# Score matmuls of two heads on the two 64-partition halves, with q and k stacks kept per image pair

## What was changed

The 16 heads become 8 units of two. The even head's stack lies on partitions 0 to 47 (maximum rows 48, 49), the odd head's on 64 to 111 (112, 113). The score matmuls of a unit are issued alternately for the two heads, over 48 or 50 partitions each, four in a row, at even head numbers only; each of the two heads has a bank of its own. A stack buffer now holds a pair of images, half of the units per load of 12 transfers; a whole load carries two images. `xt`, `qkv` and `tok` of a pair move one step earlier, v is computed after q and k, all four `tok` of pair 1 lie ahead of step 0, and a pair's stacks are loaded one step ahead. The zero fill of `qs` goes, a fill of two further `vals` buffers comes, and the loads of images 4 and 5 are issued ahead of the first stores. The diff, cut:

```diff
-    MROW = 96
-    KSTACK = MROW + 2
+    KSTACK = SPLIT + 2
+    HALF = P // 2
+    UNITS = HEADS // 2
...
-    negmax = at("negmax", 17.375, [P, NT, HEADS], fp32)
+    negmax = at("negmax", 17.375, [P, NT, 2, UNITS], fp32)
...
+    vals_more = at("vals_more", 197.25, [P, 2, NT, HEADS * VW + 16], fp32)
...
-    qs = at("qs", 133.25, [P, 2, HEADS, N], fp32r)
-    ks = at("ks", 165.25, [P, 2, HEADS, N], fp32r)
+    qs = at("qs", 133.25, [P, 2, UNITS, COLS], fp32r)
+    ks = at("ks", 165.25, [P, 2, UNITS, COLS], fp32r)
...
-        QKV = [(0, 0), (1, 0), None, (0, 1), (1, 1), None]
+        QKV = [(0, 0), (1, 0), (0, 1), (1, 1), None, None]
         tok_turns(0)
         xt_turns(0)
         qkv_turns(0)
-        turns.extend([("tok", 1, 0), ("tok", 1, 1)])
+        tok_turns(1)
...
         def has_xt(s):
+            return s % 2 == 0 and s // 2 + 1 < PAIRS
+        def has_tok(s):
+            return s % 2 == 1 and (s + 3) // 2 < PAIRS
+        def has_load(s):
             return s % 2 == 1 and (s + 1) // 2 < PAIRS
-        def has_tok(s):
-            return s % 2 == 0 and s >= 2 and s // 2 + 1 < PAIRS
...
             def store_qk(p, i):
-                n = 4 * p + i
-                op, m = (i % 2, i // 2)
-                wait_read(eng, ("qkv", p, i + i // 2))
+                op, m = QKV[i]
+                wait_read(eng, ("qkv", p, i))
                 for part, src in enumerate((qk_h, qk_l)):
-                    eng.dma_start(qk_dram[p, op, part, m * P:(m + 1) * P, :], src[:, n % 2, :].bitcast(fp32)).then_inc(s_store[n % 2], 16)
-            def load_qk(b, half):
-                p = b // 2
-                for r in range(2):
-                    eng.wait_ge(s_store[r], 32 * (2 * p + half + 1))
-                if b >= 2:
-                    eng.wait_ge(s_p2, HEADS * (b - 2) + 8 * (half + 1))
+                    eng.dma_start(qk_dram[p, op, part, m * P:(m + 1) * P, :], src[:, op, :].bitcast(fp32)).then_inc(s_store[op], 16)
+            def load_qk(p, m):
+                r = p % 2
+                for op in range(2):
+                    eng.wait_ge(s_store[op], 32 * (KE * p + m + 1))
+                if p >= 2:
+                    eng.wait_ge(s_p2, HEADS * (2 * p - 3) + 8 * (m + 1))
                 else:
-                    eng.wait_ge(s_ones, 4)
-                cols = slice((b % 2) * N, (b % 2 + 1) * N)
+                    eng.wait_ge(s_ones, r + 1)
                 for dst, op, parts in ((qs, 0, (0, 1, 0)), (ks, 1, (0, 0, 1))):
                     for slot, part in enumerate(parts):
-                        src = qk_dram[p, op, part, half * P:(half + 1) * P, cols].rearrange("(h d) t -> d h t", d=D)
-                        eng.dma_start(dst[slot * D:(slot + 1) * D, b % 2, half * HPT:(half + 1) * HPT, :].bitcast(fp32), src)\
-                           .then_inc(s_load[b % 2][half], 16)
+                        for v in range(2):
+                            rows = HALF * v + slot * D
+                            src = qk_dram[p, op, part, m * P:(m + 1) * P, :].rearrange("(u v d) t -> v d u t", v=2, d=D)[v]
+                            eng.dma_start(dst[rows:rows + D, r, m * 4:(m + 1) * 4, :].bitcast(fp32), src).then_inc(s_load[r][m], 16)
 
             def pass_neg(b, half):
                 u = 2 * b + half
                 wait_read(eng, ("neg", b, half))
-                if b >= 2:
-                    eng.wait_ge(s_p2, HEADS * (b - 2) + 8 * (half + 1))
+                if b >= 4:
+                    eng.wait_ge(s_p2, HEADS * (b - 4) + 8 * (half + 1))
+                cols = slice((b % 2) * N, (b % 2 + 1) * N)
                 for part in range(2):
-                    eng.dma_start(qs[MROW + part:MROW + part + 1, b % 2, half * HPT:(half + 1) * HPT, :].bitcast(fp32),
-                                  negrow[part * HPT:(part + 1) * HPT, u % 2, :].bitcast(fp32)).then_inc(s_nld[half], 16)
+                    for v in range(2):
+                        row = HALF * v + SPLIT + part
+                        lo = part * HPT + v * 4
+                        eng.dma_start(qs[row:row + 1, (b // 2) % 2, half * 4:(half + 1) * 4, cols].bitcast(fp32),
+                                      negrow[lo:lo + 4, u % 2, :].bitcast(fp32)).then_inc(s_nld[half], 16)
 
...
+            load_x(4)
+            load_x(5)
             for i in range(4):
                 store_qk(0, i)
-            for half in range(2):
-                load_qk(0, half)
-            for half in range(2):
-                load_qk(1, half)
-            load_x(4)
-            load_x(5)
+            for m in range(KE):
+                load_qk(0, m)
             for s in range(B + 1):
                 if s >= 1:
                     pass_neg(s - 1, 1)
-                if s == 2:
+                if has_load(s):
+                    load_qk((s + 1) // 2, 1)
+                if s == 1:
                     load_x(6)
                     load_x(7)
                 if s == 5:
...
                     load_ffn(1, 0)
                     load_ffn(1, 1)
                 if has_xt(s):
-                    store_qk((s + 1) // 2, 0)
-                    store_qk((s + 1) // 2, 1)
+                    store_qk(s // 2 + 1, 0)
+                    store_qk(s // 2 + 1, 1)
                 if s < B:
                     pass_neg(s, 0)
                 if s == 5:
                     load_ffn(0, 3)
-                if 1 <= s and s + 1 < B:
-                    load_qk(s + 1, 0)
                 if has_xt(s):
-                    store_qk((s + 1) // 2, 2)
-                    store_qk((s + 1) // 2, 3)
-                if 1 <= s and s + 1 < B:
-                    load_qk(s + 1, 1)
+                    store_qk(s // 2 + 1, 2)
+                    store_qk(s // 2 + 1, 3)
+                    load_qk(s // 2 + 1, 0)
                 if s == 4:
...
-            for b in range(2):
-                eng.memset(qs[:, b].bitcast(fp32), 0.0).then_inc(s_ones, 1)
+            eng.wait_ge(s_fold, 3)
+            eng.memset(vals_more[:], 1.0).then_inc(s_zero, 1)
             for t in range(NT):
                 tok_rstd(1, t)
+            gray_image(4)
+            gray_image(5)
...
-                        eng.tensor_reduce(negmax[:, i % 2, i - i % 2:i - i % 2 + 2],
-                                          p1[n % 3][:, :].rearrange("p (h k) -> p h k", h=2), AX.X, ALU.max, negate=True).then_inc(s_max, 1)
+                        eng.tensor_reduce(negmax[:, :, i % 2, i // 2],
+                                          p1[n % 3][:, :].rearrange("p (t k) -> p t k", t=NT), AX.X, ALU.max, negate=True).then_inc(s_max, 1)
...
-            def scores_by_query(b, i):
-                n = HEADS * b + i
-                if i % 8 == 0:
-                    eng.wait_ge(s_load[b % 2][i // 8], 16 * 6 * (b // 2 + 1))
-                if n >= 3:
-                    eng.wait_ge(s_max, n - 2)
-                t = i % 2
-                for j in range(2):
-                    h = i - t + j
-                    ins = eng.matmul(p1[n % 3][:, j * N:(j + 1) * N], qs[0:MROW, b % 2, h, t * P:(t + 1) * P],
-                                     ks[0:MROW, b % 2, h, :], start=True, stop=True)
-                ins.then_inc(s_p1, 1)
-            def scores_by_key(b, h):
-                n = HEADS * b + h
-                if h % 8 == 0:
-                    eng.wait_ge(s_nld[h // 8], 32 * (b + 1))
-                if n >= 2:
-                    eng.wait_ge(s_exp, n - 1)
+            def scores_by_query(b, u):
+                r, c = (b // 2) % 2, (b % 2) * N
+                if u % 4 == 0:
+                    eng.wait_ge(s_load[r][u // 4], 16 * 12 * (b // 4 + 1))
                 for t in range(NT):
-                    ins = eng.matmul(p2[n % 2][:, t * N:(t + 1) * N], ks[0:KSTACK, b % 2, h, t * P:(t + 1) * P],
-                                     qs[0:KSTACK, b % 2, h, :], start=True, stop=True)
-                ins.then_inc(s_p2, 1)
+                    for v in range(2):
+                        n = HEADS * b + 2 * u + v
+                        if t == 0 and n >= 3:
+                            eng.wait_ge(s_max, n - 2)
+                        rows = slice(HALF * v, HALF * v + SPLIT)
+                        ins = eng.matmul(p1[n % 3][:, t * N:(t + 1) * N], qs[rows, r, u, c + t * P:c + (t + 1) * P],
+                                         ks[rows, r, u, c:c + N], start=True, stop=True)
+                        if t == NT - 1:
+                            ins.then_inc(s_p1, 1)
+            def scores_by_key(b, u):
+                r, c = (b // 2) % 2, (b % 2) * N
+                if u % 4 == 0:
+                    eng.wait_ge(s_nld[u // 4], 64 * (b + 1))
+                for t in range(NT):
+                    for v in range(2):
+                        n = HEADS * b + 2 * u + v
+                        if t == 0 and n >= 2:
+                            eng.wait_ge(s_exp, n - 1)
+                        rows = slice(HALF * v, HALF * v + KSTACK)
```

(124 more changed lines are left out.)

## What the kernel has to compute

```python
h = tok(x)                                # gray, 3x3 Scharr edges, |.| summed / 2: (8, 256, 256)
n = layernorm(h)
q = ((n @ Wq + bq) per head) @ Wp         # 16 heads of 16
k = ((n @ Wk + bk) per head) @ Wp
v = n @ Wv + bv
h = h + softmax(q @ k.T / sqrt(16)) @ v   # per image and head, 256 x 256 scores
g = layernorm(layernorm(h)) * gamma + beta   # 2nd layernorm is the block's own
h = h + h' + 0.5 * (silu(g @ w1 + b1) @ w2 + b2)   # h' = layernorm(h); w1, w2 dequantised from int32
```

## Baseline

| what | value |
|---|---|
| time, median of 2 runs (lowest to highest) | 405.38 us (401.52 to 409.25) |
| the profiled execution: its own time, its span | 409.63 us, 407.9 us |
| mean granted TensorE clock | 0.895 of full speed |
| busy: TensorE matmul, weight load | 330.3 us (81%), 267.7 us (66%) |
| busy: VectorE, ScalarE, GpSimd | 254.1 us (62%), 168.5 us (41%), 122.3 us (30%) |
| chain that ended last | PE 52%, DMA 15%, VectorE 12%, GpSimd 9% |
| matmuls that wait for `ks` loads, all banks | 22.6 us |

### Its profile

The page is one execution under the profiler, slowest core; times in us unless marked ns, Lnnn a source line. Parts: engine busy times, 40 slices in busy tenths (PEclk is TensorE's granted clock), DMA queues, the critical chain, the costliest instruction groups (busy, mean ns, idle before and its releaser), DMA issues.

```text
span 407.9 us, 6000 instructions
## 1 busy us (share of the span) xinstructions
PE 330.3 (81%) x2176; PEld 267.7 (66%) x2176; DVE 254.1 (62%) x510; ACT 168.5 (41%) x281; POOL 122.3 (30%) x134
## 2 busy tenths in 40 slices
PE   1564895728979899799899683989887499999996
PEld 1553674527857577678577561767656499999996
DVE  5965243839665587664886399754679787835321
ACT  1741220016544455444474261532758435444420
POOL 7923960008201129010110027102617331605000
PEclk9998698959989989999899696765999789999999
DMA  7460179960687752953948829540000000000001
GB/s 231 121 127 1 49 209 123 124 168 2 164 178 181 101 58 106 180 80 54 146 155 180 174 24 120 85 151 13 3 0 2 0 2 27 27 26 28 26 27 51
DMA packets 33719, 35.95 MB, mean 88 GB/s; under 512 B 5386, under 2 KB 28826, under 8 KB 33690
## 3 DMA queue, kind: packets, MB, share of 16 engines
q1 hardware_dynamic: 33528, 35.43, 43.3%
q10 hardware_dynamic: 162, 0.15, 0.1%
HBM read 24.81 MB, written 10.49 MB: 87 GB/s over the span
## 4 chain that ended last, share of the span: by engine, by line
PE 52%; DMA 15%; DVE 12%; POOL 9%; issue 5%; SPq 4%; ACT 3%; POOLq 0%; DVEq 0%; ACTq 0%
DMA ks<-qk_parts 11%; PE p2a L1027 6%; PE av L1109 6%; PE p2b L1027 6%; PE mib L1027 5%; PE mia L1027 5%; SPq L333 4%; DVE negmax L817 3%; PE p1b L1027 3%; PE p2a L1093 3%; PE p1a L1027 3%; PE p1c L1027 3%; DMA qk_parts<-qk_l 2%; DMA qs<-negrow 2%; PE p2b L1093 2%
## 5 line engine op out<-in xcount | busy, mean ns | idle before, releaser
L955 ACT ACTIVATE probs<-p2a 128x512 f32<-128x512 f32 x64 | 38.2, 597 | 51.5 <-PE p2a L1093 50.7
L955 ACT ACTIVATE probs<-p2b 128x512 f32<-128x512 f32 x64 | 38.1, 596 | 27.3 <-PE p2b L1093 26.5
L817 DVE TENSOR_REDUCE negmax<-p1c 128x2 f32<-128x512 f32 x42 | 28.7, 683 | 28.6 <-PE p1c L1082 28.6
L817 DVE TENSOR_REDUCE negmax<-p1a 128x2 f32<-128x512 f32 x43 | 29.3, 682 | 25.3 <-PE p1a L1082 25.1
L1109 PE MATMUL av<-probs,vals 128*32 128x256 f32 x512 | 42.0, 455 | 0.6 <-ACT otr L962 0.6
L817 DVE TENSOR_REDUCE negmax<-p1b 128x2 f32<-128x512 f32 x43 | 29.4, 684 | 20.8 <-PE p1b L1082 20.8
L787 DVE TENSOR_TENSOR y_l<-yf,y_h 128x512 fp32r<-128x512 f32 x32 | 28.9, 910 | 21.2 <-ACT yf L1016 21.1
L512 POOL TENSOR_TENSOR hid<-hid,att 128x256 f32<-128x256 f32 x16 | 12.1, 760 | 94.3 <-DVE att L756 94.3
L479 POOL TENSOR_SCALAR vareps<-mv 128x2 f32<-128x2 f32 (+1 forms) x16 | 4.5, 281 | 115.2 <-DVE mv L669 115.0
L1093 PE MATMUL p2a<-qs,ks 98*128 98x256 f32 x128 | 29.9, 319 | 9.3 <-DMA qs<-negrow 8.0
L1082 PE MATMUL p1a<-ks,qs 96*128 96x256 f32 x86 | 21.4, 334 | 12.9 <-DMA ks<-qk_parts 10.8
(11 more groups left out here) (208 smaller groups left out, 906.4 us busy)
## 6 DMA issues: line engine op xcount, KB each, us to landing
xr<-in_x SPq DMA_DIRECT2D x8, 768.0 KB, 6.3
qs<-qk_parts SPq DMA_DIRECT2D x48, 128.0 KB, 4.3
ks<-qk_parts SPq DMA_DIRECT2D x48, 128.0 KB, 5.9
qk_parts<-qk_h SPq DMA_DIRECT2D x16, 256.0 KB, 2.0
qk_parts<-qk_l SPq DMA_DIRECT2D x16, 256.0 KB, 2.6
wraw<-in_L_ffn_fc_q SPq DMA_DIRECT2D x4, 512.0 KB, 4.9
wscale<-in_L_ffn_fc_scales SPq DMA_DIRECT2D x4, 512.0 KB, 5.1
out<-osb SPq DMA_DIRECT2D x16, 128.0 KB, 1.8
```

Of the source, the lines that this page charges most:

```text
L817: eng.tensor_reduce(negmax[:, i % 2, i - i % 2:i - i % 2 + 2], p1[n % 3][:, :].rearrange("p (h k) -> p h k", h=2), AX.X, ALU.max, negate=T ...
L955: eng.activation(probs[:, n % 8], p2[n % 2][:, :], ACT.Exp).then_inc(s_exp, 1)
```

## Forecast, written ahead of the run

TensorE was taken to set the pace of the eight steps, 27.75 us each, falling to about 22, with VectorE's 18.5 the next floor. Eight times about 5 us plus 2 from the start, about 41 off 405, gave 365 us, 348 to 388.

## On the chip

Slower: a run takes 4.1% more time than it did.

The changed kernel took 427.0 us (median of 11 runs, 419.43 to 429.99) beside 407.88 us for the kernel before; the ratio is 1.0414, with a 95% interval of 1.0327 to 1.0502. The profiled execution took 419.43 us, the shortest of the eleven, with a span of 417.7 us; that of the kernel before took 409.63 us, with a span of 407.9 us. So the two traces hold about 10 of the 17 to 19 us. The other executions of the changed kernel were granted clocks between 0.819 and 0.858 and are not traced.

The account below looks back on a forecast made before the run.

Parts of the forecast that it names:

- score matmuls side by side: In the eight steps, two heads on separate partition halves overlap: 3.85 us a step if fully, 3 us counted.
- stacks loaded ahead: In the eight steps, loading stacks a step ahead removes TensorE's mid-step wait, 2.28 us where it is shown.
- about 2 us from the start: Before the steps, the 6.93 us fill and 8.90 us row wait go, against a larger first load and pair 1's products.
- a clock taken as it was except in late steps: In late steps, without filling work, the clock may fall to 0.63, so they gain less than the stalls suggest.
- The order by units: In late steps TensorE waits for both exponentials of a unit before refilling either bank; the slower case puts about 0.6 us per unit.
- The strongest way to the other side: Whole kernel: weight loads prevent overlap, 64 units cost ScalarE about 0.6 us each, loads return 16 us: about 425 us; slower 0.05.

## Looking back

### Why the prediction was wrong

The forecast was 365 us, about 41 us off by its sum, from four terms: 3 us a step for score matmuls side by side, some 2 us a step for stacks loaded ahead, about 2 us from the start, and a clock taken as it was except in late steps. The kernel became about 4% slower, 427.0 against 407.88 us. In the traces the eight steps with both kinds of scores, one image each, are 9.4 us shorter together and not 40, and the first of them begins 18.6 us later and not 2 us earlier.

- **The main cause.** The gain expected of the two halves did not come, and the start of the attention steps moved back. With the same order of work but every score matmul over the full array, so that nothing ran side by side, the kernel took 420.14 us (ratio to before 1.033), no more than with halves (1.041). With the scores also issued head by head again, it took 412.61 us (1.015). That kernel still has the new schedule and loads: its step 1 begins 20.3 us later than before (101.9 against 81.6 us) and its steps 1 to 8 are 17.1 us shorter. So the measured loss is about 1.5% from the new schedule, where the late start eats all that the steps return, 1.8% from issuing two heads as a unit, and 0.8%, not resolved from zero, from the halves themselves, which should have returned 6%. The full-array kernels carry a zero fill more than the changed kernel, which puts their step 1 off by 1.0 to 1.7 us; without it the first share would be a little smaller and the last a little larger.

- **The term for the halves was mis-sized: 3 us a step expected, 0.6 measured at the same clock.** The argument took the rate of the value matmuls, 16 in 1.07 us, as the worth of tiles side by side. It left out what going into and out of a tiling costs, though the timeline of the kernel before shows it right behind those 16 (start, length, instruction):

```profile
182.43 0.50 PE L1027 MATMUL mib<-gray_h,band_h 128*128 128x512 f32 x1
182.77 0.40 PE L1027 MATMUL mib<-gray_h,band_l 128*128 128x512 f32 x1
183.00 0.40 PE L1027 MATMUL mib<-gray_l,band_h 128*128 128x512 f32 x1
```

  The first matmul behind the value matmuls is followed after 0.34 us, the next after 0.23. Around a unit of eight score matmuls such delays come to about 0.4 us, and the unit can save 0.48. The stretch from the last product before a unit to the second behind it took 1.23 us with halves and 1.31 without: 0.08 us a unit, 8 units a step. The Trainium skill, on the page "TensorEngine Tiling (Array Packing)", section "Tiling Modes", says that a change of the tiling mode drains the engine, and a change of the tile alone does not. The trace agrees: in the timeline of a unit, pairs within the halves follow each other by 0.12 us, and the delays stand where the engine enters or leaves them. With the halves kept and the heads issued one by one, so that it enters them more often and fewer heads run side by side, the kernel took 446.94 us.

- **The clock was not as before.** TensorE was granted 0.798 to 0.858 in all 20 runs of the three kernels with halves (as changed, with two image loads put back, and head by head), 0.894 to 0.916 in all 8 runs with full-array scores in the new schedule, and 0.878 to 0.906 in the runs of the kernel before beside them. At the mean of 0.835 the changed kernel spent 138 us at 1.2 GHz (417.7 x 0.165 / 0.5), the kernel before 86 us. Step 3 ran near the full clock in both orders by units, and there the halves won 1.1 us (26.7 against 27.8); in step 2 they were granted 0.76 against 0.89 and lost 1.8 us. Adding 128 full-array matmuls, 15 us of work, to the changed kernel raised the clock to 0.886 and left the time as it was (ratio 1.0446). That the low clock costs time is shown; what in the halves brings it about is not, only that it fell with them in the same order of work in which the full array kept it.

- **The start was forecast 2 us better and came out 18.6 us worse.** The 6.93 us fill of the stacks did leave the chain, and TensorE's first wait for maximum rows, 8.04 us, was gone. But the third product of pair 0 now waited 5.6 us for a store behind two image loads, and the four edge filters of pair 1 and its normalisation lie ahead of the first maximum, which comes at 76.7 instead of 66.1 us. The q, k and v products of pair 1 then make step 0 23.5 instead of 15.5 us long. The work moved forward left the light step 5, which shrank by 6.6 us (29.5 to 22.9) and no more: TensorE had nothing in work for 5.3 of the 22.9 us, 4.3 of them in one wait for maximum rows. The forecast took the wait for these rows for gone; over steps 1 to 8 it was 8.0 us before and 7.3 after, and in step 5 the rows stood behind twelve stack transfers. Putting two image loads back behind the stacks moved step 1 forward by only 2.1 us. No run put pair 1's work itself back; that it holds the rest of the late start is read from the chain of waits and the step lengths.

- **The order by units was named as a risk and not counted in the sum.** It cost 7.5 us in the full array (420.14 against 412.61); in the traces TensorE had nothing in work for 7.7 us more of steps 1 to 8 with it, 5.0 of that in waits for maxima and 1.9 for exponentials. The strongest way to the other side that the forecast named, about 425 us, came near the measured time by luck: it put 0.6 us on each of 64 units, 38 us, left the late start out, and its reason for the halves, that weight loads would keep them from overlapping, was not what happened: the two heads' matmuls start together.

- **The loads a step ahead took away the wait that they were meant to, and returned little.** The forecast's way to the other side had 16 us for them, and TensorE's waits for stack loads in steps 1 to 8 did go from 17.8 us to nothing. But in the changed kernel its time with nothing in work in these steps fell only from 33.1 to 30.9 us: waits for maxima grew from 3.3 to 14.5 us. With the full array and heads one by one it fell to 27.5. That the steps of that kernel shrank by 17.1 us, near the 16, is partly chance: 11.5 of it is less busy time of TensorE (186.9 to 175.4 us), of which the q, k and v products of pair 1, moved ahead of step 1, are about 8.4 (an estimate: 24 of 512 columns at 0.23 us and 24 of 256 at 0.12).

### What to carry to other kernels

Matmuls on separate row halves do run side by side, but price the way in and out before using them: here about 0.4 us for each visit of eight 256-column matmuls, against 0.48 us saved, so a longer run in one tiling would be needed to gain much (no run here tried one). Filling two banks of a ring as one unit takes away the overlap that the ring was for. A wait that is taken away is gained only as far as no other stands behind it: here the waits for maxima grew by 11.2 us as those for loads fell by 17.8. Work moved a step earlier is gained only if the steps that it leaves can shrink and the start has room for it; read both from the traces step by step.

### What was not expected of the hardware

The granted TensorE clock followed the form of the score matmuls: 0.798 to 0.858 in the runs of three kernels with 48- and 50-partition halves, 0.894 to 0.916 with 112 and 114 partitions in the same schedule, in one case with the same order of work and TensorE in work for 33.97 of 34.90 us. In the changed kernel it stood at 1.2 GHz from 126.3 to 143.4 us with TensorE in work for nine tenths of that, and rose 1 us after the long q and k products began; with the full array the low stretch at the same work lasted from 129.6 to 136.4 us. And 15 us of added full-array work cost nothing that could be told (ratio 1.0446 against 1.0414), with the clock up from 0.835 to 0.886. Finally, heads that were issued one after the other, each on its own half, ran side by side all the same where nothing lay between them.
